# Splitting the gate logs into three bf16 numbers, and moving stores, two normalisations and the last tile's steps, in a mixed attention and feed-forward kernel

### What is the reference?

```
x = x + norm(block1(norm(x)))
block1(x): h = ln(x);  v = h Wv;  o = sigmoid(h Wo);  log_f, log_i = log_sigmoid(h Wf), log_sigmoid(h Wi)
           F = cumsum(log_f);  P[t,s] = exp(log_i[s] + F[t] - F[s]) for s <= t
           x = x + o * (P v) / (rowsum(P) + 1e-6)
           m = ln(x) W1 (1024 to 3072);  x + square(leaky(m)) W2 (3072 to 1024)
x = x + norm(block2(norm(x)))
block2(x): W1', W2' = weighted sums of the top 32 of 256 low-rank products (1024 to 4096, 4096 to 1024)
           gelu(x W1') W2'
```

### Which lines change?

- Gates: `tlf` is gone. `gates2` splits `lg` into three bf16 numbers `lgx` (copy, subtract, copy, subtract, each on 128x8), and signals `s_tl` once, at the end. `gate_cols` makes three small bf16 products and waits for `s_tl` in place of `s_lg`; `gate_bc` makes six bf16 products of 128 columns in place of one f32 product of 256. A bf16 copy of `tri` is made at the start.
- First feed-forward: `norm_y(4g-1)` from fb 2 to fb 4, `stream(4g-1)` from fb 3 to fb 6, `norm_x1(4g-1)` from fb 6 to fb 9.
- Second feed-forward: the output stores are issued by SyncE, set between its chunk loads; GpSimd keeps the loads of `x1r`. `combine` takes the moments of the second tile, half by half, ahead of the addition for the first tile. The very last tile is normed, added and stored in two halves of 512 columns.

```diff
             def gate_cols(j):
-                e.wait_ge(s_lg, j + 1)
-                e.matmul(psE[:, 272:276], tri, lg[j % 2]..., start=True, stop=True)
+                e.wait_ge(s_tl, j + 1)
+                for x in range(3):
+                    e.matmul(psE[:, 272:276], trib, lgx[j % 2][:, 8 * x:8 * x + 8]..., start=(x == 0), stop=(x == 2))
             def gate_bc(j, p):
-                e.matmul(psE[:, 0:256], ones, tlf[:, p * 256:(p + 1) * 256], start=True, stop=True).then_inc(s_gb, 1)
+                for b in range(2):
+                    for x in range(3):
+                        c = 8 * x + 2 * (2 * p + b)
+                        mm = e.matmul(psE[:, b * 128:(b + 1) * 128], lgx[j % 2][:, c:c + 1].to_broadcast([128, 128]), trib,
+                                      start=(x == 0), stop=(x == 2))
+                mm.then_inc(s_gb, 1)
...
             def gates2(j):
-                for i in range(4):
-                    o = v.tensor_scalar(tlf[:, i * 128:(i + 1) * 128], tri, lg[p][:, 2 * i:2 * i + 1], None, op0=ALU.mult)
+                v.tensor_copy(x[:, 0:8], lg[p]).then_inc(*dv.up())
+                v.wait_ge(*dv.now())
+                v.tensor_tensor(lgr, lg[p], x[:, 0:8], op=ALU.subtract).then_inc(*dv.up())
+                v.wait_ge(*dv.now())
+                v.tensor_copy(x[:, 8:16], lgr).then_inc(*dv.up())
+                v.wait_ge(*dv.now())
+                v.tensor_tensor(x[:, 16:24], lgr, x[:, 8:16], op=ALU.subtract).then_inc(s_tl, 1)
...
-                    if fb == 3 and g >= 1:
+                    if fb == 6 and g >= 1:
                         stream(4 * g - 1)
...
-                    if fb == 2 and g >= 1:
+                    if fb == 4 and g >= 1:
                         norm_y(4 * g - 1)
-                    if fb == 6 and g >= 1:
+                    if fb == 9 and g >= 1:
                         norm_x1(4 * g - 1)
...
+            def store(v):
+                t = tile_of(v)
+                e.wait_ge(s_out, v + 1)
+                e.dma_start(out_d[t * 128:(t + 1) * 128, :], (y3a, y3b)[v % 2][v // 2 % 2]).then_inc(s_os[v % 2], 16)
             for g in range(NG):
                 for c in range(16 * g + 4, 16 * g + 20):
+                    if g >= 1 and c in (16 * g + 4, 16 * g + 6):
+                        store(4 * g - 2 + (c - 16 * g - 4) // 2)
                     if c < 16 * NG:
                         load_w1(c)
                 if g + 1 < NG:
                     load_xnT(g + 1)
+                store(4 * g)
+                store(4 * g + 1)
```

More of the change, by code:

```diff
@@ L153, in build_program @@
     em_ = [arena(f"em{p}", 128, F32, 186.0625 + 0.5 * p) for p in range(4)]
-    tlf = arena("tlf", 512, F32, 188.0625)
+    trib = arena("trib", 128, BF16, 188.0625)
+    lgr = arena("lgr", 8, F32, 188.3125)
+    lgx = [arena(f"lgx{p}", 24, BF16, 188.375 + 0.0625 * p) for p in range(2)]
     g2bc = arena("g2bc", D, F32, 190.0625)
@@ L219, in build_program, with tile_of @@
     tailb = [psD, psA[:, 0:512], psA[:, 512:1024]]
+    def tile_of(v):
+        return 4 * (v // 4) + v // 2 % 2 + 2 * (v % 2)
     def cbank(j):
@@ L440, in _ @@
                     load_xnT(g + 1)
+                store(4 * g)
+                store(4 * g + 1)
+            store(NT - 2)
+            for n in range(2):
+                h = slice(512 * n, 512 * n + 512)
+                e.wait_ge(s_out, NT + n)
+                e.dma_start(out_d[(NT - 1) * 128:NT * 128, h], y3b[1][:, h]).then_inc(s_os[1], 16)
+            for p in range(2):
+                e.wait_ge(s_os[p], 16 * (16 + p))
         @block.gpsimd
@@ L591, in _ @@
                 for v in (2 * q, 2 * q + 1):
-                    t = tile_of(v)
-                    e.wait_ge(s_out, v + 1)
-                    e.dma_start(out_d[t * 128:(t + 1) * 128, :], (y3a, y3b)[v % 2][q % 2]).then_inc(s_os[v % 2], 16)
                     if v + 2 < NT:
+                        e.wait_ge(s_out, v + 1)
                         load_x1r(v + 2)
-            for p in range(2):
-                e.wait_ge(s_os[p], 16 * 16)
         @block.tensor
@@ L649, in gate_cols @@
             def gate_cols(j):
-                e.wait_ge(s_lg, j + 1)
-                e.matmul(psE[:, 272:276], tri, lg[j % 2].rearrange("p (t w) -> p w t", w=2)[:, 0, :],
-                         start=True, stop=True)
+                e.wait_ge(s_tl, j + 1)
+                for x in range(3):
+                    e.matmul(psE[:, 272:276], trib, lgx[j % 2][:, 8 * x:8 * x + 8].rearrange("p (t w) -> p w t", w=2)[:, 0, :],
+                             start=(x == 0), stop=(x == 2))
             def gate_bc(j, p):
-                e.wait_ge(s_tl, 2 * j + p + 1)
+                e.wait_ge(s_tl, j + 1)
                 if j + p >= 1:
                     e.wait_ge(s_E, 2 * j + p)
-                e.matmul(psE[:, 0:256], ones, tlf[:, p * 256:(p + 1) * 256], start=True, stop=True).then_inc(s_gb, 1)
+                for b in range(2):
+                    for x in range(3):
+                        c = 8 * x + 2 * (2 * p + b)
+                        mm = e.matmul(psE[:, b * 128:(b + 1) * 128], lgx[j % 2][:, c:c + 1].to_broadcast([128, 128]), trib,
+                                      start=(x == 0), stop=(x == 2))
+                mm.then_inc(s_gb, 1)
             def num(k):
@@ L948, in gates2 @@
                 v.wait_ge(s_lg, j + 1)
-                for i in range(4):
-                    o = v.tensor_scalar(tlf[:, i * 128:(i + 1) * 128], tri, lg[p][:, 2 * i:2 * i + 1], None, op0=ALU.mult)
-                    if i % 2 == 1:
-                        o.then_inc(s_tl, 1)
+                x = lgx[p]
+                v.tensor_copy(x[:, 0:8], lg[p]).then_inc(*dv.up())
[5 more added lines that the diff above has]
+                v.tensor_tensor(x[:, 16:24], lgr, x[:, 8:16], op=ALU.subtract).then_inc(s_tl, 1)
             def gates3(j):
@@ L1041, in _ @@
             o.then_inc(s_ini, 1)
+            v.tensor_copy(trib, tri)
             v.tensor_copy(idb, idf).then_inc(s_ini, 1)
@@ L1212, in stats3, with aggr3 @@
                 v.bn_stats(st[w][:, 6:12], right).then_inc(*dv.up())
+                aggr3(w)
+            def aggr3(w):
                 v.wait_ge(*dv.now())
@@ L1238, in combine @@
                 v.tensor_tensor(yc[:, lo], b4, yc[:, lo], op=ALU.add).then_inc(s_u, 1)
+                v.wait_ge(s_u, m + 7)
+                v.bn_stats(st[1][:, 0:6], yc[:, lo]).then_inc(*dv.up())
+                v.wait_ge(s_y, 8 * q + 8)
+                v.tensor_tensor(yc[:, hi], b2, yc[:, hi], op=ALU.add).then_inc(s_u, 1)
+                v.wait_ge(s_u, m + 8)
+                v.bn_stats(st[1][:, 6:12], yc[:, hi]).then_inc(*dv.up())
+                aggr3(1)
                 v.wait_ge(s_yn5, 2 * q + 1)
@@ L1241, in combine @@
                 v.tensor_tensor(ya, ya, x1r[0], op=ALU.add).then_inc(s_out, 1)
[L1242 to L1245, removed]
                 v.wait_ge(s_yn5, 2 * q + 2)
                 v.wait_ge(s_x1r[1], 16 * (q + 1))
-                v.tensor_tensor(yc, yc, x1r[1], op=ALU.add).then_inc(s_out, 1)
+                if q < 2 * NG - 1:
+                    v.tensor_tensor(yc, yc, x1r[1], op=ALU.add).then_inc(s_out, 1)
+                else:
+                    v.tensor_tensor(yc[:, lo], yc[:, lo], x1r[1][:, lo], op=ALU.add).then_inc(s_out, 1)
+                    v.wait_ge(s_yn5, 2 * q + 3)
+                    v.tensor_tensor(yc[:, hi], yc[:, hi], x1r[1][:, hi], op=ALU.add).then_inc(s_out, 1)
             for g in range(NG):
@@ L1462, in _ @@
                     norm_a(2 * g + t)
-            norm_b(2 * NG - 1)
+            a.wait_ge(s_rs5, NT)
+            for n in range(2):
+                h = slice(512 * n, 512 * n + 512)
+                a.activation(y3b[1][:, h], y3b[1][:, h], AF.Identity, bias=mv2[1][:, 4:5], scale=mv2[1][:, 3:4]).then_inc(s_yn5, 1)
     return nc
```

2 lines of the change are left out of this document (removed).

### Where does the old version spend its time?

How to read it: one execution, slowest core, us unless ns; L and a number is a source line. 1 busy time by engine, 2 the same in 40 slices (tenths; PEclk the granted TensorE clock), 3 DMA queues, 4 the chain that set the end, 5 groups by cost and what they waited for, 6 DMA issues and landing times.

```text
span 2359.7 us, 31598 instructions; the slowest of 8 cores (2350.8 to 2359.7 us)
## 1 busy us (share of the span) xinstructions
PE 2275.5 (96%) x10687; PEld 1044.3 (44%) x10900; DVE 1108.3 (47%) x1914; ACT 770.9 (33%) x1067; POOL 410.8 (17%) x526
## 2 busy tenths in 40 slices
PE   7799999999999999999999999999999999999996
PEld 3344444444444444444444444444444444444442
DVE  3576666664767876876763010122314132322313
ACT  5454434421433433443353111323132222213131
POOL 1222211201232232232233111000001010000101
PEclk9899999999999999999999999999999999999998
DMA  8568766658744345344349644245363544535341
GB/s 270 133 174 163 152 139 148 138 143 218 232 141 123 109 137 143 100 129 139 84 151 234 126 72 89 85 112 152 81 186 99 145 134 107 160 99 161 84 131 54
DMA packets 265951, 323.13 MB, mean 137 GB/s; under 512 B 76225, under 2 KB 207425, under 8 KB 263361
## 3 DMA queue, kind: packets, MB, share of 16 engines
q1 hardware_dynamic: 239682, 216.23, 31.5%
q0 software_dynamic: 21504, 96.48, 19.6%
q10 hardware_dynamic: 4608, 8.39, 0.9%
HBM read 283.31 MB, written 79.69 MB: 154 GB/s over the span
## 4 chain that ended last, share of the span: by engine, by line
PE 85%; DVE 4%; issue 4%; DMA 3%; ACT 2%; POOL 1%; SPq 0%; DVEq 0%; ACTq 0%; POOLq 0%
PE psC L856 9%; PE psD L692 7%; PE psB L815 6%; PE psA L815 6%; PE psC L801 6%; PE psE L856 5%; PE psD L856 5%; PE psC L838 4%; PE psB L867 3%; PE psB L605 3%; PE psA L605 3%; PE psE L801 3%; PE psD L801 3%; PE psA L867 3%; PE psC L867 3%
## 5 line engine op out<-in xcount | busy, mean ns | idle before, releaser
L856 PE MATMUL psC<-xnT,w1r 128*128 128x512 bf16 x1004 | 229.9, 379 | 2.2 <-ACT w2pb L1417 1.2
L453 POOL TENSOR_TENSOR mva<-mva,powc 128x1 f32<-128x1 f32 x64 | 48.7, 761 | 997.2 <-DVE mva L1216 787.8
L692 PE MATMUL psD<-blk,resw 128*128 128x512 bf16 x847 | 196.0, 382 | 9.0 <-DMA blk<-b1t,idxu 4.9
L801 PE MATMUL psC<-h2T,w1a_b 128*128 128x512 bf16 x752 | 172.7, 379 | 3.4 <-ACT wst L1310 1.4
L815 PE MATMUL psA<-w2a_b,mT 128*128 128x512 bf16 x753 | 167.4, 379 | 0.8
L815 PE MATMUL psB<-w2a_b,mT 128*128 128x512 bf16 x753 | 167.4, 379 | 0.8
L856 PEld LDWEIGHTS psC<-xnT,w1r 128*128 128x128 bf16 x1024 | 100.1, 98 | 122.2 <-issue 1.6
L1172 DVE SCALAR_TENSOR_TENSOR prel<-prel 128x512 f32<-128x512 f32 x192 | 137.1, 727 | 32.1 <-ACT prel L1388 32.1
L1203 DVE TENSOR_TENSOR gA<-gA 128x512 bf16<-128x512 bf16 x48 | 20.4, 425 | 266.5 <-ACT gA L1456 266.5
L692 PEld LDWEIGHTS psD<-blk,resw 128*128 128x128 bf16 x864 | 84.2, 98 | 108.6 <-issue 12.3
L856 PE MATMUL psE<-xnT,w1r 128*128 128x512 bf16 x503 | 120.2, 379 | 0.5
(11 more groups left out here) (236 smaller groups left out, 3488.3 us busy)
## 6 DMA issues: line engine op xcount, KB each, us to landing
w1r<-w1c_scr SPq DMA_DIRECT2D x128, 512.0 KB, 4.0
xs<-x SPq DMA_DIRECT2D x32, 512.0 KB, 11.8
xb_scr<-xs SPq DMA_DIRECT2D x32, 512.0 KB, 7.6
xa<-xb_scr SPq DMA_DIRECT2D x32, 512.0 KB, 4.2
xr<-xb_scr SPq DMA_DIRECT2D x32, 512.0 KB, 3.8
xo<-x SPq DMA_DIRECT2D x32, 512.0 KB
x_scr<-yb SPq DMA_DIRECT2D x32, 512.0 KB, 5.1
x1r<-x_scr POOLq DMA_DIRECT2D x32, 512.0 KB, 6.6
```

Source lines behind the costliest of these rows:

```text
L453: e.tensor_tensor(m[:, 3:4], m[:, 2:3], powc[:, 0:1], op=ALU.pow).then_inc(*po.up())
L692: mm = e.matmul(cbank(j), resw[:, (i // 4) * 8192 + q * 512 + (i % 4) * 128:(i // 4) * 8192 + q * 512 + (i % 4 + 1) * 128], blk[n % 2][:, ...
L801: mm = e.matmul(fcb[j % 4], w1a_b[:, c * HA + fb * 128:c * HA + (fb + 1) * 128], h2T[g % 2][:, c * 512:(c + 1) * 512], start=(c == 0), sto ...
L856: mm = e.matmul(fcb[j % 4], w1r[c % 4][:, i * 256 + a % 2 * 128:i * 256 + a % 2 * 128 + 128], xnT[:, i * 512:(i + 1) * 512], start=(i == 0 ...
```

### How fast was the old version?

| | |
|---|---|
| median of 3 runs | 2362.2 us (2358.71 to 2497.8) |
| the profiled execution, its own time | 2361.23 us |
| its span, slowest core (core 0) | 2359.7 us |
| spans of the 8 cores | 2350.8 to 2359.7 us |
| busy: TensorE / VectorE / ScalarE / GpSimd | 96% / 47% / 33% / 17% |

### What was predicted before the run?

TensorE, 96% busy, bounds the kernel, with VectorE the second bound in up(1) to up(6). 2361.2 + 23.4 + 0 - 3.0 = 2381.6 us on the profiled execution, median 2382; 8 in 10 range 2360 to 2395.

### Faster or slower?

The edit cost 1.0% of the run time.

| | before | changed |
|---|---|---|
| median | 2360.24 us (5 runs) | 2384.77 us (5 runs, 2382.75 to 2387.24) |
| ratio | | 1.0104, 95% interval 1.0088 to 1.0120 |
| the profiled execution, its own time | 2361.23 us | 2382.75 us |
| span of its slowest core (core 0 in both) | 2359.7 us | 2381.1 us |

The change makes the kernel slower by 1.0%, clear of the noise. In some executions of any kernel here the cores of one die show a lower granted clock and take some per cent longer (2497.8 us among the five of before); medians count every execution, ratios and intervals leave these out.

The account below looks back on a forecast made before the run.

Parts of the forecast that it names:

- the chain through GpSimd's list: First feed-forward: `shift_h2` waits 4.4 us behind GpSimd's factor, `add_b2` and next factor; 3.9 a group, +23.4 us.
- Rival B: TensorE's clock falls after each new stall in the first feed-forward; slower, 2396 us; chance 0.07.
- +2.3 each, all of it shown: First feed-forward: slow clock costs 2.3 us in each of six groups if nothing hides it, 14 us.
- The give-back of 0.6 us: First feed-forward: a leaky step slowed to 1.27 us from 0.69 during GpSimd's factor no longer is; 0.6 saved a group.
- The gates: Scan: small changes on VectorE and TensorE disappear in TensorE's wait for `stS`; sum 0, bounds -2.5 to +3.5 us.
- a wait of 0.97: Scan: TensorE's 0.97 us wait for `stS`, in which the gates' later date was to disappear.
- Rival D: Scan: the bf16 products don't do what they say, each weight load shown; part of +3.5 us, chance within the forecast's 0.76.
- The end: After the last product: VectorE ends at 2345.1, not 2346.9, and the store lands sooner; -3.0 us, bounds -1 to -4.
- the halves: Last tile: norm and addition in two halves, the second following the first, cut 0.5 us in sum.
- Rivals A and C: A: not slower, today's stalls vanish, 2353 us, chance 0.14. C: a SyncE store holds back a chunk, 2417, chance 0.03.
- the signs named: New profile: `shift_h2` waits 4 to 5 us six times, `prel` waits some 30, scan's `stS` wait within 0.3 of 0.97.

Follow-up runs that it names:

- b_moves: The kernel before with only the three moves of the first feed-forward (`norm_y`, `stream`, `norm_x1`): 2384.17 us, ratio 1.0102 to the kernel before.

### Why was the prediction right, and where its terms were off?

**The cause and the size of the loss: right.** The first feed-forward lost 25.9 us for 23.4 forecast, and it lost them where the chain through GpSimd's list put them: `shift_h2` waits 4.35 us (4.4), stalls of 3.2 and 1.6 at fb 14 and 16 (some 3, and a second one), 46.66 to 46.80 us in the groups at full clock (46.7), up(7) unchanged. TensorE's waits for `prel` are 24.8 us for some 30 forecast; three groups lose part of their time in slow matmuls instead. The moves alone give it, the moves undone take it back, GpSimd's order set right takes it back with the moves in place, and more work in the chain makes it longer, one for one.

**Rival B came true in half the groups.** On core 0 the clock was low after 3 of the 6 stalls at a price of 0.8 to 1.1 us each, against the same groups on cores that did not pay it. The forecast had +0.4 for it inside up and gave the case 0.07; it supplies the difference of 25.9 to 23.4, as b_moves, with no such group, shows by +23.2. The "+2.3 each, all of it shown" did not happen: the second stall swallowed 1.6.

**The give-back of 0.6 us: right, for a reason read wrongly.** VectorE had no leaky step of 1.27 us by fb 4. But the forecast says that the slow leaky step at 699.28 met GpSimd's factor. By the earlier trace rows the factor began at 699.96; what ran at 699.28 was `add_b2`, 697.66 to 700.00, and 700.00 + 0.69 is within 0.15 us of the step's end at 700.55. So the row already showed `add_b2` holding off VectorE. I used the rule for one leaky step only, and my first two expectations for GpSimd's order left it out; they came out 12 us too fast each.

**The gates: 0 forecast, +2.4 to +3.4 measured, at the edge of the bound.** The mis-sized term is VectorE's split, 0.1 us longer by the forecast and 0.2 in the trace: the four small instructions keep 0.27 start to start as taken, but the scalings' successor had started before the last of them ended. That is VectorE's date for `stS`, which TensorE waits for, so it is paid in full. The forecast counted on a wait of 0.97 that stands at k = 11 alone, and took 0.1 back from `gate_bc(j, 1)`, which the wait for `pm` kept. Rival D did not occur: the bf16 products were cheaper than the f32 ones; a cost of its size came by another way.

**The end: -3.0 forecast, -5.3 measured, outside its bound of -1 to -4.** Its terms failed in opposite directions. VectorE's end was to come 1.8 sooner and came 0.3 sooner. The new order sets the first tile's addition beside GpSimd's pow, which took 1.50 us in place of 0.55. And the halves, which were to save 0.5, saved nothing: from the start of the last norm to VectorE's end it is 2.63 us in both kernels. These are the rows of the changed kernel, GpSimd's and then VectorE's; they answer to the earlier trace rows:

```profile
2368.63 1.50 POOL L476 TENSOR_TENSOR mva<-mva,powc 128x1 f32<-128x1 f32 x1 [4.46 <-DVE mva L1246]
```

```profile
2368.50 1.23 DVE L1278 TENSOR_TENSOR y3a<-y3a,x1r 128x1024 f32<-128x1024 f32 x1
```

And what follows VectorE was to be 1.2 shorter and was 5.0 shorter. Issue and landing gave what was forecast (DMA issues of the changed kernel, answering to the earlier trace rows):

```profile
out<-y3b SPq DMA_DIRECT2D x2, 256.0 KB, 2.1
```

The rest, 3.8 us, is the term that the forecast left out. It added up to the landing of the last store and took what follows, 9.3 us before (2350.4 to 2359.7), as unchanged. What follows is GpSimd's closing `DRAIN`, and with the stores on SyncE it no longer waits for the landing. The end now hangs on GpSimd's last factor, so the slow pow counts there in full.

**Luck in the total.** The profiled execution was forecast at 2381.6 us and took 2382.75. The first feed-forward (+2.5) and the scan (+3.4) came out longer than forecast, the end (-2.3) and the gather at the start (-2.4), which no term covers, shorter. The size and the place of the loss were forecast; the agreement to 1 us was not.

**Rivals A and C** did not occur: TensorE's lead does not cover a wait of 4.4 us, and the second feed-forward is 842.77 us in both kernels, so no store held back a chunk. Of the signs named, the wait for `stS` missed: 0.47 us, not within 0.3 of 0.97.

### What carries over to other kernels?

Before a step is moved in one engine's list, read the list of the engine that serves it: what the moved step releases there, and what stands in that list between it and the next thing anyone waits for. In these groups, where VectorE is full, a better order of its work brought nothing, but an idle microsecond in front of it cost a full one. Set GpSimd's large additions beside VectorE instructions with one SBUF input. Have the last store of a kernel issued by SyncE and let GpSimd's list end early: its closing instruction took 9 to 10.6 us here, and the store can land meanwhile. And before one tile is taken for all, see whether its waits stand in the others too.

### What did the runs show of the hardware that was not expected?

- A GpSimd instruction of 128x1 took 1.50 us beside a VectorE addition with two SBUF inputs and 0.55 without it; a VectorE square took 2.74 us beside GpSimd's `add_b2` in place of 0.69, and `shift_h2` 3.15 in place of 1.28. The statistics kept their 0.68 to 0.69 beside `add_b2`.
- With the last stores issued by GpSimd the span ends 12.5 to 12.8 us after VectorE's last instruction, with SyncE 7.8 to 8.1. GpSimd's closing `DRAIN` takes 9.1 us after its own store has landed and 10.6 when its list ends with a small computation; the other engines' last ones took 0.007 to 4.1.
- After stalls of the same length TensorE's granted clock differed from core to core in one execution: behind 3.55 us it was 0.50 (core 0, up(1)) and behind 3.56 us 1.00 (core 2, up(1)); behind 3.19 us it was 1.00 (core 0, up(2)) and 0.50 (core 3, up(3)).
